# An adaLN block with delta-rule attention and experts: the stages outside the attention reordered

**Profiler page.** One profiled execution on the slowest core, in us unless ns is written; L12 is line 12 of the kernel. 1 busy time (PEld: TensorE's weight loads), 2 busy tenths in 40 slices (PEclk: granted clock), 3 DMA queues, 4 the chain that ended last, 5 costly groups with the idle time before them and its releaser, 6 DMA issues. The chain is left out here.

```text
span 5704.4 us, 144819 instructions
## 1 busy us (share of the span) xinstructions
PE 5245.8 (92%) x43641; PEld 3604.9 (63%) x43896; DVE 4753.3 (83%) x9899; ACT 4238.4 (74%) x9122; POOL 1944.3 (34%) x1431
## 2 busy tenths in 40 slices
PE   5899999999999999999999999999999999999856
PEld 3566666666666666666666666666666666666622
DVE  3788888888888888888888888888888888888744
ACT  3677777777777777777777777777777777777622
POOL 1333333333333333333333333333333333333300
PEclk7999999999999999999999999999999999999978
DMA  3121212121212121212121212121111112111021
GB/s 130 59 72 56 74 56 78 56 74 56 78 56 74 56 74 60 74 56 74 56 78 56 74 56 77 57 71 60 68 66 65 65 62 72 61 69 61 23 79 55
DMA packets 185262, 377.15 MB, mean 66 GB/s; under 512 B 89952, under 2 KB 94432, under 8 KB 185056
## 3 DMA queue, kind: packets, MB, share of 16 engines
q1 hardware_dynamic: 185184, 376.33, 19.1%
HBM read 360.00 MB, written 16.25 MB: 66 GB/s over the span
## 5 line engine op out<-in xcount | busy, mean ns | idle before, releaser
L670 PE MATMUL p_proj<-hid,w_in 128*128 128x512 f32 x3072 | 1632.6, 614 | 176.2 <-ACT z_t L888 146.6
L1022 DVE SCALAR_TENSOR_TENSOR conv<-pre,taps,conv 128x512 f32<-128x512 f32 x1536 | 1190.9, 789 | 47.8 <-ACT conv L883 35.6
L1229 POOL TENSOR_TENSOR o_sc<-o_sc,neg_half 128x8 f32<-128x8 f32 x128 | 211.1, 1650 | 1667.9 <-DVE o_sc L1159 1667.9
L936 ACT ACTIVATE x_bd<-p_tr 128x1024 bf16<-128x1024 bf16 x640 | 651.0, 1017 | 80.3 <-PE p_tr L727 80.2
L670 PEld LDWEIGHTS p_proj<-hid,w_in 128*128 128x128 f32 x3072 | 485.8, 191 | 252.7 <-ACT z_t L888 190.6
L1096 DVE TENSOR_TENSOR y_h<-p_lev,y_h 128x512 bf16<-128x512 f32 x640 | 441.2, 689 | 158.3 <-PE p_lev L733 158.3
L1196 POOL TENSOR_TENSOR low<-g_row,consts 128x1024 f32<-128x1024 f32 x128 | 300.7, 2349 | 666.4 <-ACT dec L921 666.2
L864 PE MATMUL p_out<-h_t,w_out 128*128 128x512 f32 x1024 | 502.0, 613 | 0.8 <-DVE h_t L1164 0.8
L1075 DVE SCALAR_TENSOR_TENSOR ga<-p_out,neg_c,dec 128x256 f32<-128x256 f32 x1024 | 423.1, 473 | 79.0 <-issue 77.6
L1224 POOL TENSOR_TENSOR state_dec<-state,g_exp 128x256 f32<-128x256 f32 x256 | 156.9, 613 | 957.5 <-DVE state L1151 643.6
L1088 DVE TENSOR_TENSOR q_h<-p_lev,consts 128x512 bf16<-128x512 f32 x640 | 437.3, 683 | 2.8 <-PE p_lev L718 2.8
(11 more groups left out here) (209 smaller groups left out, 12921.8 us busy)
## 6 DMA issues: line engine op xcount, KB each, us to landing
w_in<-in_w_in SPq DMA_DIRECT2D x128, 768.0 KB, 4.3
hid<-h_scratch SPq DMA_DIRECT2D x128, 512.0 KB, 5.4
g_row<-rows_scratch SPq DMA_DIRECT2D x128, 512.0 KB, 3.4
e_row<-exp_rows_scratch SPq DMA_DIRECT2D x128, 512.0 KB, 3.7
w_out<-in_w_out SPq DMA_DIRECT2D x128, 256.5 KB, 2.7
w<-in_w SPq DMA_DIRECT2D x32, 176.0 KB
x<-in_x SPq DMA_DIRECT2D x8, 512.0 KB, 10.4
h_scratch<-x SPq DMA_DIRECT2D x8, 512.0 KB, 2.6
```

What stands on the lines that cost most here:

```text
L670: last = pe.matmul(p_proj[tile % 2][:], w_in[p][:, kt, tile * P:(tile + 1) * P], hid[p][:, kt, :], start=(kt == 0), stop=(kt == KT - 1))
L936: act.activation(x_bd[:].rearrange("p u i -> p (u i)"), p_tr_h, ACT.Copy).then_inc(s["xbd"], 1)
L1022: dve.scalar_tensor_tensor(conv[:, tile, :], pre[:, tile, j:j + S], taps[p][:, tile, j:j + 1], conv[:, tile, :], ALU.mult, ALU.add).then_i ...
```

**Old kernel.**

- time, median of 3 (lowest, highest): 5707.17 us (5705.51, 5712.14)
- the profiled execution's own time; its span: 5706.21 us; 5704.4 us
- busy, whole span: PE, DVE, ACT, POOL: 92%, 83%, 74%, 34%
- first stage: issues of the stores of h, first to last: 45.2 to 88.0 us
- attention: issues of its loads of h, first to last: 130.2 to 5277.4 us
- 60 to 80 us: PE busy, DVE busy, granted clock: 14.57 us, 12.18 us, 0.87
- 100 to 120 us: PE busy, DVE busy, granted clock: 6.55 us, 11.27 us, 0.67
- 5600 to 5640 us: PE busy, DVE busy, granted clock: 29.46 us, 22.63 us, 0.87
- 0 to 20 us: share of the DMA engines, rate: 0.85, 327 GB/s

**Reference program.**

```python
mod = (silu(c) @ wmod).reshape(8, 6, 1, 256)
sa, ca, ga, sb, cb, gb = (mod[:, i] for i in range(6))    # ga, gb: magnitude at least 0.25
h = layernorm(x) * (1 + ca) + sa                          # x: [8, 512, 256]
x = x + ga * attention(h)                                 # gated delta rule, 16 key and 32 value heads
h = layernorm(x) * (1 + cb) + sb
logits = einsum('bd,ed->be', h.mean(axis=1), gate_W)      # 6 experts, one choice for each sample
vals, idx = top_k(softmax(logits), 2); vals /= vals.sum(-1)
t = gelu(einsum('bsd,bkdf->bksf', h, W1[idx]) + b1[idx])  # f = 176
e = einsum('bksf,bkfd->bksd', t, W2[idx]) + b2[idx]
x = x + gb * einsum('bk,bksd->bsd', vals, e)
```

**Patch.** In the first stage, TensorE's order gives the gate products of sample b in turn b+7 (it was b+4), the modulation vector in turn 3 (it was 1), and ScalarE's modulation of a sample comes one turn later. The last stage is written anew in phases without a hardware loop. Phase one takes the layer norm of all eight samples: x and h stay in SBUF, the variance is taken with the squares as the stationary operand and one column moving, so that a token row has its sum, root and inverse on one partition as 128 x 4 values for a sample, and a product of ones with a diagonal tile spreads the inverse over all partitions; the normalised h is scaled and shifted on ScalarE, which also sums it for the gate. Then one choice is made for all eight samples, on eight partitions. Phase two computes the experts: the 352 hidden rows are tiles of 128, 128 and 96 rows, four weight buffers are in flight, and the up products of sample b+1 stand ahead of the down products of sample b.

```diff
-    return [("ident", P), ("mean", P), ("ones", P), ("tri", P), ("bound", CH), ("eye", HB), ("mask", LEVELS * HB)]
+    return [("ident", P), ("mean", P), ("ones", P), ("tri", P), ("bound", CH), ("eye", HB), ("mask", LEVELS * HB),
+            ("upper", P), ("lower", P)]
...
         "bound": np.where(m >= r, 0.0, -BIG), "eye": t == f, "mask": np.concatenate(masks, axis=1),
+        "upper": np.broadcast_to(m < F - P, (P, P)), "lower": np.broadcast_to(m >= F - P, (P, P)),
...
             pe.wait_ge(consts_in, 16)
-            for it in range(B + 4):
+            for it in range(B + 7):
                 if it < B:
                     mean(it)
                 if 0 <= it - 1 < B:
                     var(it - 1)
-                if it == 1:
+                if it == 3:
                     modulation()
-                if 0 <= it - 4 < B:
-                    gate_inputs(it - 4)
+                if 0 <= it - 7 < B:
+                    gate_inputs(it - 7)
...
             act.wait_ge(eps_done, 1)
-            for it in range(B + 4):
+            for it in range(B + 5):
                 if it < B:
                     square(it)
                 if 0 <= it - 1 < B:
                     root(it - 1)
-                if 0 <= it - 4 < B:
-                    modulate(it - 4)
+                if 0 <= it - 5 < B:
+                    modulate(it - 5)
...
 
-            for it in range(B + 2):
+            for it in range(B + 3):
                 if it < B:
                     centre(it)
                 if 0 <= it - 2 < B:
                     inverse(it - 2)
-                if it == 2:
+                if it == 4:
...
+    ROWS = ((0, 0, P, 0, 0), (0, P, F, 1, 0), (1, 0, 2 * P - F, 1, F - P), (1, 2 * P - F, F, 2, 0))
+    TILES = (P, P, 2 * F - 2 * P)
+    WB = 4
...
+        x, h = sb("ex_x", [P, B, KT, S]), sb("ex_h", [P, B, KT, S])
+        std, diag = sb("ex_std", [P, B, NC]), two("ex_diag", [P, NC, P])
+        y, xsq, eps = two("ex_y", [P, KT, S]), two("ex_xsq", [P, KT, S]), sb("ex_eps", [P, 1])
+        w_gate, h_sum = sb("w_gate", [P, KT, E]), sb("h_sum", [P, KT, B])
+        logit, prob = sb("logit", [B, 8]), sb("prob", [B, 8])
+        top, top_at = sb("top", [B, 8]), sb("top_at", [B, 8], U32)
+        stat, share, spread = sb("stat", [B, 4]), sb("share", [B, 2]), sb("spread", [B, 2, B])
+        share_all = sb("share_all", [P, 3, B])
+        w1, w2 = [sb(f"w1_{n}", [P, KT, 2 * F + 2]) for n in range(WB)], [sb(f"w2_{n}", [P, 3, D + 1]) for n in range(WB)]
+        b2w = two("b2w", [P, KT])
+        act_t, out_t = two("act_t", [P, 3, S]), two("out_t", [P, KT, S])
+        p_h, p_gate = [pb(f"p_h{n}") for n in range(3)], pb("p_gate")
+        p_o = [pb(f"p_o{n}") for n in range(4)]
+        p_mean, p_var, p_inv = p_o[0:2], p_o[2:4], p_h[0:2]
...
+            def load(b):
+                if b >= 2:
+                    sp.wait_ge(summed, b - 1)
+                    sp.sem_inc(passed, 1)
+                sp.dma_start(x[:, b], io["x"][b]).then_inc(xy_in[b % 2], 16)
+                sp.dma_start(y[b % 2][:].rearrange("p k t -> p (k t)"), scratch["y"][b]).then_inc(xy_in[b % 2], 16)
...
+            def weights(b):
+                if b == 0:
+                    sp.wait_ge(gstep, CHOSEN)
+                    sp.sem_inc(passed, 1)
+                if b >= 2:
+                    sp.wait_ge(w_got[b % 2], b // 2 * 6 * 16)
+                    sp.sem_inc(passed, 1)
+                if b >= WB:
+                    sp.wait_ge(down_mm, (b - WB + 1) * KT)
+                    sp.sem_inc(passed, 1)
+                e = [sp.value_load(top_at[b:b + 1, k:k + 1], min_val=0, max_val=E - 1) for k in range(2)]
+                for k in range(2):
+                    sp.dma_start(w1[b % WB][:, :, k * (F + 1):(k + 1) * (F + 1)], io["w1"][e[k], :, :, k:k + F + 1])\
+                      .then_inc(w_got[b % 2], 16)
+                for k, r0, r1, tile, at in ROWS:
+                    sp.dma_start(w2[b % WB][at:at + r1 - r0, tile, :], io["w2"][e[k], r0:r1]).then_inc(w_got[b % 2], 16)
...
+            def send(b):
+                sp.wait_ge(out_done, (b + 1) * KT)
+                sp.sem_inc(passed, 1)
+                sp.dma_start(io["out"][b], out_t[b % 2][:]).then_inc(out_sent[b % 2], 16)
...
+            load(0)
...
+            for b in range(1, B):
+                load(b)
+            for b in range(min(WB, B)):
+                weights(b)
+            for b in range(B):
+                if b + WB < B:
+                    weights(b + WB)
+                send(b)
...
+            def mean(b):
+                pe.wait_ge(summed, b + 1)
...
+                for kt in range(KT):
+                    last = pe.matmul(p_mean[b % 2][:], const["mean"], x[:, b, kt, :], start=(kt == 0), stop=(kt == KT - 1))
+                last.then_inc(mean_mm, 1)
...
+            def var(b):
+                pe.wait_ge(squared, b + 1)
...
+                for c in range(NC):
+                    for kt in range(KT):
+                        last = pe.matmul(p_var[b % 2][:, c:c + 1], xsq[b % 2][:, kt, c * CH:(c + 1) * CH], const["mean"][:, 0:1],
+                                         start=(kt == 0), stop=(kt == KT - 1))
+                last.then_inc(var_mm, 1)
...
+            def inverse_rows(b):
+                pe.wait_ge(rstd_done, (b + 1) * 2)
...
+                pe.matmul(p_inv[b % 2][:], const["ones"], diag[b % 2][:].rearrange("p c i -> p (c i)"), start=True, stop=True)\
+                  .then_inc(inv_mm, 1)
...
+            def choice():
+                pe.wait_ge(gate_in, 16)
+                pe.wait_ge(h_done, B)
+                for kt in range(KT):
+                    last = pe.matmul(p_gate[0:B, 0:E], h_sum[:, kt, :], w_gate[:, kt, :], start=(kt == 0), stop=(kt == KT - 1))
+                last.then_inc(gate_mm, 1)
+                pe.wait_ge(gstep, SPREAD)
+                for at, parts in ((0, (("ones", 0),)), (2, (("ones", 1),)), (1, (("upper", 0), ("lower", 1)))):
+                    for n, (mask, k) in enumerate(parts):
+                        last = pe.matmul(p_gate[:, at * B:(at + 1) * B], const[mask][0:B, :], spread[:, k, :],
+                                         start=(n == 0), stop=(n == len(parts) - 1))
+                last.then_inc(share_mm, 1)
+            def up(b):
+                pe.wait_ge(w_got[b % 2], (b // 2 + 1) * 6 * 16)
+                if b == 0:
+                    pe.wait_ge(normed, B)
+                at = 1
+                for n, rows in enumerate(TILES):
...
+                    for kt in range(KT):
+                        last = pe.matmul(p_h[n][0:rows, :], w1[b % WB][:, kt, at:at + rows], h[:, b, kt, :],
+                                         start=(kt == 0), stop=(kt == KT - 1))
+                    last.then_inc(up_mm, 1)
...
+            def down(b):
+                pe.wait_ge(w2_done, b + 1)
...
+                for o in range(KT):
+                    for n, rows in enumerate(TILES):
+                        last = pe.matmul(p_o[b % 2 * 2 + o][:], w2[b % WB][0:rows, n, o * P:(o + 1) * P], act_t[b % 2][0:rows, n, :],
+                                         start=(n == 0), stop=(n == 2))
+                    last.then_inc(down_mm, 1)
...
+            for it in range(B + 2):
+                if it < B:
+                    mean(it)
+                if 0 <= it - 1 < B:
+                    var(it - 1)
+                if 0 <= it - 2 < B:
+                    inverse_rows(it - 2)
+            choice()
+            pe.wait_ge(std_done, B)
+            pe.wait_ge(centred, B)
+            up(0)
+            for b in range(B):
+                if b + 1 < B:
+                    up(b + 1)
+                down(b)
...
+            def square(b):
+                act.wait_ge(centred, b + 1)
...
+                act.activation(xsq[b % 2][:], h[:, b], ACT.Square).then_inc(squared, 1)
...
+            def root(b):
+                act.wait_ge(var_mm, b + 1)
+                act.activation(std[:, b], p_var[b % 2][:, 0:NC], ACT.Sqrt, bias=eps[:]).then_inc(std_done, 1)
...
+            def modulate(b):
...
+                for kt in range(KT):
+                    last = act.activation(h[:, b, kt, :], h[:, b, kt, :], ACT.Identity,
+                                          bias=const["mod"][:, b, SHIFT_B + kt:SHIFT_B + kt + 1],
+                                          scale=const["mod"][:, b, SCALE_B + kt:SCALE_B + kt + 1],
+                                          accum_out=h_sum[:, kt, b:b + 1])
+                last.then_inc(h_done, 1)
...
+            for it in range(B + 4):
+                if it < B:
+                    square(it)
+                if 0 <= it - 1 < B:
+                    root(it - 1)
+                if 0 <= it - 4 < B:
+                    modulate(it - 4)
+            act.wait_ge(gstep, 3)
+            act.activation(prob[:], logit[:], ACT.Exp, bias=stat[:, 1:2], accum_out=stat[:, 2:3]).then_inc(exp_done, 1)
+            for b in range(B):
```

(265 more changed lines are left out.)

18 lines of the change are left out of this document (5 added, 13 removed).

**Predicted.** It took the kernel as bound by TensorE in the untouched attention, with chains of waits between engines setting the pace at both ends. 5707 - 98 (last stage) - 6 (first stage) = 5603 us, range 5586 to 5624 us.

**Effect.** The kernel now needs 2.3% less time.

The changed kernel takes 5576.8 us (5575.23 to 5578.15, 4 runs) against 5707.8 us (5705.51 to 5712.14, 4 runs): a ratio of 0.9769, 95% interval 0.9753 to 0.9786.

What follows compares the result with a forecast made beforehand.

Steps and rivals of the forecast that it cites:

- The direction and the cause in the last stage: Last stage: chains of waits between engines set the pace; it falls from 271 to 173 us, about 98 us less.
- Phase two, its weights and the end: Last stage: 10 us exposed wait for weights at the choice, 86 plus 3 us of expert products, 6 us last output.
- the 89 us: Phase two: 24 passes a sample at 0.45 us, 10.8 us, make 86 us, plus 3 us for a slow first product.
- Phase one: Last stage's norms: TensorE sets 6.5 us a sample, 52 us for eight; with first load and drain 68 us.
- The first stage: First stage: without gate products between the means, samples come out nearer VectorE's pace; 6 us off.
- The strongest way to the other side: Last stage: TensorE at half clock, 9 and 22 us a sample, weights 3 more: 290 us, kernel 5720; slower 0.01.
- the forecast's first load, drain, choice and end: Last stage, fixed terms: 5.5 us first load, 10 us drain, 10 us choice with its weight wait, 6 us last output.

**Why the kernel got faster, and why the prediction fell short.**

**The main cause.** TensorE no longer waits in every sample for the other engines. The last stage now takes the layer norms of all samples first (phase one), then one expert choice, then the experts (phase two). In this stage, from its first load to the end, TensorE's idle time fell from 99.9 to 29.0 us, and its busy time from 170.9 to 135.0 us. In the first stage its gate products no longer hold the next mean behind ScalarE's scaling, and the attention starts at 106.4 instead of 130.2 us. 106.8 us from the last stage and 23.8 us from the first are nearly all of the 131 us between 5707.8 and 5576.8. With the first stage put back alone the changed kernel took 5603.1 us, so the last stage makes four fifths of it.

**The direction and the cause in the last stage: right.** The prediction, 5603 us, said that chains of waits set the pace at both ends while the attention stays as it is. Between its first and last load the attention took 5147 us in both kernels. That the expert choice was exposed in each sample is shown: with the choice made once in the kernel before, and the rest kept, it took 5679.2 us, 31 us less. Of the fall in TensorE's busy time, 64 fewer passes (MATMUL instructions) for tiles of 128 rows explain most: with as many passes put back the changed kernel took 5603.4 us, 26.6 us more. A further part is the clock: the four passes of the mean took 3.78 us at a granted clock of 0.51 behind the idle time before (5526.38 us), and 1.88 us at 1.00 in the changed kernel (5440.41 us); over the stage the mean's busy time fell from 29.9 to 21.0 us. The short roots are worth 21 us (below). These three measured parts, 31, 26.6 and 21 us, were taken in different kernels and need not add; they leave some 28 of the 107 us. That rest (output and sum on VectorE ahead of the next mean, the square ahead of the variance, the clock) is read from the traces and was not undone alone.

**Phase two, its weights and the end: right in size, in part by luck.** Forecast were 10 us for the choice and the weights, 89 us for the expert products and 6 us behind them; measured 10.3, 89.8 and 5.2 us. TensorE was busy for 86.5 of the 89.8 us at a granted clock of 0.96. Two errors in the 89 us offset each other. The 24 passes of a sample took 10.3 us, not 10.8, 4 us less over eight samples. But TensorE waits once for 3.3 us: the last sample's down products stand for the weights that VectorE scales only behind the output of the sample ahead. They then took 6.98 us at a granted clock of 0.77, where the others took 5.16 us, 1.8 us more. No term of the forecast held this wait.

**Phase one: the wrong engine.** The prediction took TensorE as the limit at 6.5 us a sample and 68 us for the phase, first load and drain included, since it held VectorE's share to be smaller. The phase took 58.8 us (5409.41 to 5468.17), at 5.8 us a sample, and the limit was VectorE: 1.32 + 1.14 + 0.19 + 0.69 + 1.13 = 4.5 us of work and 1.3 us in which it stands for ScalarE, where the root of 0.26 us comes in order behind the next sample's square of 1.06 us. TensorE's work ran beside it, 4.9 us in a turn, less than the 6.5 us that it was given. With the roots as full tiles again the turn was 8.6 us and the kernel 5597.8 us, 21 us more: moving one column of sums and taking the inverse of 128 x 4 values instead of 128 x 512 is worth that. The Trainium skill, VectorE: DVE Perf Modes, section "First, the fixed hardware budget", says that the reciprocal is an iterative divide with a repeat count. If the repeats take time, its cost should stand out against other operations on as many elements, and the traces agree: 3.35 us on 128 x 512 against 0.69 us for a product of two such tiles. On 128 x 4 it took 0.19 us.

**The first stage: the right direction, a quarter of the size.** This step missed most. The prediction took 6 us off, because TensorE's gate products would no longer stand between the means, and gave no sum for it; the attention starts 23.8 us earlier. The gate products cost as a wait and not as work: scaling on ScalarE stands behind the square and root of later samples, gate products stand behind the scaling, and the next mean behind those, so that all of it was one ring, 9.7 us in one turn (52.11 to 61.84 us), in which VectorE had 4.6 us of work. Three turns of the ring took 29.2 us; with the gate products late three turns took 13.0 us. That kernel, the one before with the gate products late and nothing else, took 5682.6 us, 27.7 us less. The rest of the first stage's change without that delay (the modulation vector two turns later, the scaling and the gate products one turn later) took 5703.2 us, 7.1 us less, with one mean fewer behind gate products. The times before had part of the hint: the stores of h went out over 42.8 us, 6.1 us each, while a reciprocal and a subtraction are 4.6 us, and the difference over seven samples is 10.6 us, already more than 6. A second effect is smaller: the gate products now run while VectorE is still inverting, and the time from the last store of h to the attention's first load fell from 42.2 to 38.8 us (39.0 us with the gate products late alone).

These two steps, 23.8 - 6 = 17.8 us in the first stage and 68 - 58.8 = 9.2 us in phase one, make up the 26 us by which the forecast was too high.

**The strongest way to the other side** did not come. It was a last stage of 290 us and a kernel of 5720 us, with half the clock in both phases and 3 us a sample of waiting for weights. The granted clock was 0.81 in phase one and 0.96 in phase two, and the weights were waited for once, 4.6 us. Its own terms, 9 x 8, 22 x 8 and 3 x 8 us with the forecast's first load, drain, choice and end, add up to 303 us and not to 290.

**A cost that looked large and is not the cause.** ScalarE's table loads in the last stage fell from 31 to 3, 1.283 us each, 36 us of its time. The Trainium skill, ScalarE: Activation LUTs, section "What ACT_TABLE_LOAD costs", gives about 1283 ns for each, which is what this trace shows. But in a middle turn of the kernel before, the load ahead of the first gelu ended at 5530.15 us, while TensorE was still at the mean (5526.38 us and 3.78 us long), so it lay beside the chain:

```profile
5528.87 1.28 ACT L1343 ACT_TABLE_LOAD   x1 [9.38 <-DMA b<-in_b]
```

The chain of waits of the last stage holds two loads before (5654.49 and 5661.82 us) and two after (5424.62 and 5468.18 us). No run here took the loads away alone.

**What to carry to other kernels.**

Where several engines run in turns, follow one turn around through every engine's order: a product that stands ahead of the next sample's first step, and itself waits for that turn's last step, closes a ring, and its price is the length of the ring, not its own. Put such a consumer enough turns behind that nothing of a later sample waits for it. Here it was put seven turns behind, after the last of the eight means; a shorter delay that also opens the ring was not run. Where the scaling was moved along with it, one turn later, the ring stayed closed, and 7.1 us were gained instead of 27.7. And before a limit is named for a new stage, add up each engine's turn with its waits on the others, since a short step on a second engine (here a root of 0.26 us behind a square) can cost the busiest one 1.3 us.

**What the runs showed of the hardware.**

A product with one moving column is paid by its weight load. In phase one, at a granted clock of 1.00, the 16 instructions of the variance took 1.95 us and their weight loads 1.86 us, as much as 4 passes of 512 columns (1.88 us):

```profile
5440.41 1.88 PE L1318 MATMUL p_o<-ex_x,consts 128*128 128x512 f32 x4
...
5442.24 1.86 PEld L1327 LDWEIGHTS p_o<-consts,ex_xsq 128*128 128x128 f32 x16 [0.79 <-ACT ex_xsq L1398]
5442.25 1.95 PE L1327 MATMUL p_o<-consts,ex_xsq 128*128 128x1 f32 x16
```

So the short roots paid on VectorE, whose turn fell from 8.6 to 5.8 us, and not on TensorE.
